# First attention of a two-layer block: the multiplication by the inverse row sums on VectorE instead of GpSimd

## The chip, the core and the metric

The kernel runs on one core of a Trainium2 chip. The metric is the time of one execution on the device in microseconds (us). Before the change it is 2395.6 us, the median of three runs (2392.69 to 2395.85). Five engines work side by side, each with its own queue that it takes in order: TensorE (PE; PEld is its loading of weights), VectorE (DVE), ScalarE (ACT), GpSimd (POOL) and SyncE (SP), which here only issues DMAs. They wait for each other by semaphores.

## What is computed

One sequence of 2048 tokens of 256 features passes a cross attention, a spiking feed-forward network, a second cross attention with a network of its own, and a quantised feed-forward network. The change touches the first attention alone: 16 heads of 64 features, 1597 keys from the context (and 4 further ones, done elsewhere in the kernel), softmax over the keys.

```python
def _attention(q_in, k_in, v_in):
    q = _split_heads(q_in)
    k = _split_heads(k_in)
    v = _split_heads(v_in)
    s = jnp.einsum('bhid,bhjd->bhij', q, k) * SCALE
    p = jax.nn.softmax(s, axis=-1)
    o = jnp.einsum('bhij,bhjd->bhid', p, v)
    return _merge_heads(o)
```

## The kernel before

Both attentions come from one function, `attention`; the first is called with two heads at a time (`hp=2`, so `own_sum` is true): 8 pairs of heads ("groups") by 4 blocks of 512 queries give N = 32 blocks. A block works on 13 chunks of 128 keys. For each chunk TensorE makes scores in PSUM (lines 974 and 965), ScalarE takes the exponential into a ring of five buffers `probs` (1127, and 1125 for the last chunk, in which both heads are merged into one tile), and TensorE multiplies by the values (987).

Three further threads run through a block.

- *Looks.* The softmax needs a shift, the negative row maximum. While block n is computed, TensorE makes plain scores of block n + 1 in 32 pieces (935), VectorE reduces each to its maximum (1055) and, after 16 and after 32 pieces, to the shifts (1059). TensorE turns the shifts into a row (944), ScalarE copies the row beside the queries (1109), and only then can the next block's scores begin. The pieces go through three PSUM banks.
- *Row sums.* The exponentials of a block are added up chunk by chunk, on GpSimd for even chunks (794 for five adds, 792 for the two halves of the merged chunk) and on VectorE for odd ones (794, five adds). VectorE joins both sums in the next block, after look 3 (1066); TensorE spreads them over partitions (995), ScalarE copies them (1134), and SyncE sends them through memory into a compact form.
- *Inverse and apply.* After look 20 of the next block VectorE takes the reciprocals (821). SyncE sends them to memory (826) and back, spread over 128 partitions, into `recip` (830). Then `apply` multiplies the unnormalised result of the previous block, which ScalarE has copied into `attn` (1149), by `recip`, in place: one operation of 128 partitions x 512 float32 elements (837). It waits for `recip_in` (the DMA) and `out_copied` (ScalarE's copy).

No planner sets the order; each engine's sequence is written out. On VectorE `whole_block(n, last)` goes through the 32 looks k of the next block and puts the join, the reciprocals and the adds between them at fixed k. On GpSimd a loop runs the seven adds of a block, with `apply` after the fifth (`APPLY_AFTER = 4`). SyncE's queue, in the first three blocks of a group, also loads the next group's queries, keys and values, one load per two chunks of values finished; `spread_inverse` stands between these loads.

The last block has no looks to do for a next one (`final`): VectorE goes through the same k without reductions. The multiplication of the very last block is left to `tail.pool`, which runs in the next stage.

Of the kernel before, what the change touches and what calls it, by code (L numbers as in the profile page):

```python
# [20 lines left out]
ALU = mybir.AluOpType  # L21
# [638 lines left out]
def attention(nc, mem, sem, name, hp, groups, passes, p1_rows, shift, scale, ring, attn, copies, rows, keep, next_loads=None):  # L660
# [17 lines left out]
    own_sum = hp == 2  # L678
# [5 lines left out]
    N = groups * BLOCKS  # L684
# [7 lines left out]

    TAIL_AT = {8: "spread"} if own_sum else {}
    JOIN_AT, INVERT_AT = 3, 20 if own_sum else 10
    APPLY_AFTER = 4
    ADDERS = 2
    PACED = 2
    ADDS = [len(range(a, KCH, ADDERS)) - 1 + (a == (KCH - 1) % ADDERS) for a in range(ADDERS)]
# [16 lines left out]
    def bank_of(kind, i):  # L715
        return banks[items.index((kind, i))]
# [26 lines left out]
    recip, compact, inverse = keep(f"{name}_recip", [P, BLK]), keep(f"{name}_compact", [P, hp, TPB]), keep(f"{name}_inverse", [P, hp, TPB])  # L743
    if own_sum:
        spread_sums = keep(f"{name}_spread_sums", [P, BLK])
    else:
        outs = keep(f"{name}_outs", [P, BLK])
    with ExitStack() as ctx:  # L748
# [12 lines left out]
        def s(n):  # L761
            return sem(f"{name}_{n}")
# [9 lines left out]
        out_copied = s("out_copied")  # L772
        sums_out, compact_in, inverted = s("sums_out"), s("compact_in"), s("inverted")
        inverse_out, recip_in, attn_done = s("inverse_out"), s("recip_in"), s("attn_done")
        block = ctx.enter_context(nc.Block())

        def add_chunk(engine, ops, a, k, n):

            c = min(a + ADDERS * (k + 1), KCH - 1)
            engine.wait_ge(probs_ready, n * NS + c + 2)  # L780
            if k == 0:

                engine.wait_ge(spread_ready, n + 1)
                first = probs[:, a % ring]
            else:
                engine.wait_ge(sums_added[a], n * ADDS[a] + ADDS[a] + k)
                first = sums[a]
            if c == merged:

                j = k - (ADDS[a] - 2)  # L790
                rows = slice(64 * j, 64 * j + rows_of(c, ORG))
                ops.tensor_tensor(sums[a][rows, j, :], sums[a][rows, j, :], probs[rows, c % ring, 0, :], ALU.add).then_inc(sums_added[a], 1)  # L792
            else:
                ops.tensor_tensor(sums[a][:], first if k == 0 else first[:], probs[:, c % ring], ALU.add).then_inc(sums_added[a], 1)  # L794
# [23 lines left out]
        def invert(dve, n):  # L818

            dve.wait_ge(compact_in, n * 16 + 16)  # L820
            nc.vector.reciprocal(inverse[:], compact[:]).then_inc(inverted, 1)
# [7 lines left out]
            for j in range(hp):  # L829
                sp.dma_start(recip[width * j:width * (j + 1), :], rows[1, j].partition_broadcast(width)).then_inc(recip_in, 16)  # L830

        def apply(pool, n):

            pool.wait_ge(recip_in, n * (16 * hp) + 16 * hp)
            pool.wait_ge(out_copied, n + 2)
            cols = slice(n * BLK, (n + 1) * BLK) if isinstance(n, int) else bass.ds(n * BLK, BLK)
            nc.gpsimd.tensor_tensor(attn[:, cols], attn[:, cols] if own_sum else outs[:], recip[:], ALU.mult).then_inc(attn_done, 1)  # L837

        @block.gpsimd
        def _(pool):  # L840
            if own_sum:
                nc.gpsimd.memset(vst[:, :, merged, :], 0.0).then_inc(prepared, 1)
                pool.wait_ge(prepared, 1)
                nc.gpsimd.memset(kst[shift:shift + 1, :, :, last_stack, :], 1.0).then_inc(prepared, 1)
                pool.wait_ge(prepared, 2)
                nc.gpsimd.memset(kst[shift:shift + 1, :, :, last_stack, keys:], 0.0).then_inc(ones_set, 1)
            else:
                nc.gpsimd.memset(kst[shift:shift + 1, :, :, last_stack, :], 1.0).then_inc(ones_set, 1)
            pool.wait_ge(ones_set, 1)
            if not own_sum:  # L850

                nc.gpsimd.memset(outs[:], 1.0).then_inc(prepared, 1)  # L852
                pool.wait_ge(prepared, 1)
                nc.gpsimd.memset(mem.w1[:], 0.0).then_inc(mem.w1_zeroed, 1)
                pool.wait_ge(mem.w1_zeroed, 1)

                pool.sem_inc(attn_done, 2)
                with pool.Fori(0, N - 1) as n:
                    apply(pool, n)
            if own_sum:  # L860

                for a in range(ADDERS):
                    nc.gpsimd.memset(sums[a][:], 1.0).then_inc(prepared, 1)
                pool.wait_ge(prepared, 4)

                pool.sem_inc(sums_added[0], ADDS[0])
                pool.sem_inc(attn_done, 2)
                for k in range(ADDS[0]):
                    add_chunk(pool, nc.gpsimd, 0, k, 0)
                with pool.Fori(0, N - 1) as n:  # L870
                    for k in range(ADDS[0]):
                        add_chunk(pool, nc.gpsimd, 0, k, n + 1)
                        if k == APPLY_AFTER:
                            apply(pool, n)

        @block.sync
        def _(sp):
# [170 lines left out]
        @block.vector  # L1048
        def _(dve):
            def reduce_look(k, m):  # L1050

                j, t, quarter = k // PER_HEAD, k // QUARTERS % TPB, k % QUARTERS
                bank = bank_of("look", k)
                dve.wait_ge(look_ready, m * UNITS + k + 1)
                nc.vector.tensor_reduce(peaks[:, j * TPB + t, quarter:quarter + 1], ps[:, bank, 0:PIECE], AX.X,  # L1055
                                        ALU.max).then_inc(look_reduced, 1)
                if k % PER_HEAD == PER_HEAD - 1:
                    dve.wait_ge(look_reduced, m * UNITS + k + 1)
                    nc.vector.tensor_reduce(shifts[:, j * TPB:(j + 1) * TPB], peaks[:, j * TPB:(j + 1) * TPB],
                                            AX.X, ALU.max, negate=True).then_inc(shifts_ready, 1)  # L1060

            def join(n):

                for a in range(ADDERS):
                    dve.wait_ge(sums_added[a], n * ADDS[a] + 2 * ADDS[a])
                nc.vector.tensor_tensor(sums[1][:], sums[0][:], sums[1][:], ALU.add).then_inc(sums_joined, 1)

            def whole_block(n, last=None, final=False):
                adds = 0
                for k in range(UNITS):  # L1070
                    if not final:
                        reduce_look(k, n + 1)
                    if last is not None and k == INVERT_AT:
                        invert(dve, last)
                    if own_sum and last is not None and k == JOIN_AT:
                        join(last)
                    if own_sum and adds < ADDS[1] and k >= UNITS * (1 + ADDERS * (adds + 1) + 1) // (NS - 1):
                        add_chunk(dve, nc.vector, 1, adds, n)
                        adds += 1
                if not own_sum:  # L1080

                    dve.wait_ge(values_done, n * KCH + 2 * KCH)
                    dve.wait_ge(attn_done, n + 2)
                    nc.vector.tensor_copy(outs[:], ps[:, O_BANK, :]).then_inc(out_copied, 1)
                for k in range(adds, ADDS[1] if own_sum else 0):
                    add_chunk(dve, nc.vector, 1, k, n)


            dve.sem_inc(out_copied, 1)
            for k in range(UNITS):  # L1090
                reduce_look(k, 0)
            if own_sum:

                dve.sem_inc(sums_added[1], ADDS[1])
                dve.sem_inc(sums_joined, 1)
            whole_block(0)
            with dve.Fori(0, N - 2) as n:
                whole_block(n + 1, n)
            whole_block(N - 1, N - 2, final=True)
            if own_sum:  # L1100
                join(N - 1)
# [76 lines left out]
        spread_inverse(sp, N - 1)  # L1178

    tail = Named()  # L1180
    tail.sp, tail.dve, tail.pool = last_rows, lambda dve: invert(dve, N - 1), lambda pool: apply(pool, N - 1)
    tail.done, tail.count = attn_done, N + 2
    return tail

# [726 lines left out]
def program(nc, I, out):  # L1911
    with ExitStack() as top:
# [64 lines left out]
        with ExitStack() as first:  # L1977

            qs = keep(first, "qs_attn0", [P, PAIRS, TOK])
            mem.attn0 = qs  # L1980
            mem.qs = qs[:].bitcast(BF16).rearrange("p g (s n) -> p g s n", s=2)
            mem.wo = keep(first, "wo", [P, PAIRS, D])
            mem.ipaT, mem.ipaU = keep(first, "ipaT", [P, TOK]), keep(first, "ipaU", [P, D])
            prologue(nc, I, S, mem, sem)
            tail = attention(nc, mem, sem, "a0", hp=2, groups=PAIRS, passes=[(0, P), (1, DH0 + 1)], p1_rows=P, shift=DH0,
                      scale=DH0 ** -0.5, ring=5, attn=qs[:].rearrange("p g n -> p (g n)"), copies=copies0, rows=S.rows[:, 0:2],
                      keep=lambda name, shape: keep(first, name, shape))
            first_ffn(nc, I, S, mem, sem, tail)
# [29 lines left out]
```

## Time and profile before

| | |
|---|---|
| median of three runs | 2395.6 us |
| the profiled execution by itself | 2390.07 us |
| its span, first to last instruction | 2388.3 us |
| busy share of the span: PE, DVE, ACT, POOL | 92%, 72%, 48%, 27% |
| mean granted TensorE clock | 0.959 of 2.4 GHz |
| GpSimd multiplications of the first attention (line 837) | 32, from 326.8 to 1246.3 us |

The page divides the span into 40 slices; in those of the first attention TensorE is busy for nine tenths or more and its clock is granted in full. Line numbers are those of the kernel before. A row of a timeline can hold several instructions that follow each other (x5); then its length is from the first one's start to the last one's end. What stands in brackets is the time that the engine was idle before it, and what ended that.

### The profile page before, as it was taken

The page shows a single profiled execution, that of the slowest core. Times are in us where ns is not written, and L with a number is a line of the kernel's source. Part 1 is how long each engine was busy: PE and PEld are TensorE (multiplying, and loading weights), DVE is VectorE, ACT ScalarE, POOL GpSimd, SP SyncE. Part 2 cuts the span into 40 slices and gives each one's busy share as a digit, 9 for nine tenths or more (in the row PEclk, how much of TensorE's full clock was granted, in tenths as well). Part 3 has the DMA queues.
Part 4 walks back from the last instruction along what each step waited for, and adds up shares of the span by engine and source line. Part 5 has one row for each costly group of instructions (what it writes and reads, how often), then busy time and mean ns, then how long its engine had stood idle before and what let it go on. Part 6 is the DMA issues. An engine that isn't in the chain of part 4 may idle for free. (4 is left out here: it accounts for less than half of the span.)

```text
span 2388.3 us, 50931 instructions
## 1 busy us (share of the span) xinstructions
PE 2195.6 (92%) x18996; PEld 1150.5 (48%) x18996; DVE 1729.4 (72%) x3192; ACT 1141.7 (48%) x1305; POOL 652.2 (27%) x353
## 2 busy tenths in 40 slices
PE   7999799999999999999989983999999999999927
PEld 4455344444444444455557651444444444446416
DVE  5635677777777777777734675898988989644494
ACT  1213255545554555555531220577777777822591
POOL 0000355555555555555531212000000000050000
PEclk9999799999999999999999995799999999999968
DMA  6430501111111111110010004500211200010001
GB/s 180 165 119 10 129 11 34 48 33 48 34 48 32 49 34 48 34 47 10 10 49 1 14 14 85 85 12 11 54 26 35 44 7 11 12 45 0 0 0 36
DMA packets 102141, 99.36 MB, mean 42 GB/s; under 512 B 45437, under 2 KB 78563, under 8 KB 101957
## 3 DMA queue, kind: packets, MB, share of 16 engines
q1 hardware_dynamic: 89958, 84.07, 13.9%
q10 hardware_dynamic: 11998, 12.51, 2.4%
q8 instruction: 156, 2.56, 0.5%
q14 instruction: 29, 0.23, 0.0%
HBM read 59.34 MB, written 24.62 MB: 35 GB/s over the span
## 5 line engine op out<-in xcount | busy, mean ns | idle before, releaser
L1055 DVE TENSOR_REDUCE a_peaks<-ps 128x1 f32<-128x400 f32 (+1 forms) x2048 | 1053.5, 568 | 216.3 <-PE ps L935 199.4
L1127 ACT ACTIVATE a_probs<-ps 128x1024 f32<-128x1024 f32 x800 | 795.4, 1022 | 553.2 <-PE ps L974 495.2
L935 PE MATMUL ps<-a_kst,a_qst 96*32 96x401 bf16 (+1 forms) x6144 | 726.0, 347 | 45.6 <-POOL a_outs L852 17.6
L974 PE MATMUL ps<-a_qst,a_kst 97*32 97x512 bf16 (+2 forms) x6336 | 760.5, 382 | 6.8 <-ACT a_probs L1127 2.0
L987 PE MATMUL ps<-a_probs,a_vst 128*64 128x512 f32 (+2 forms) x3328 | 666.7, 593 | 0.6 <-ACT a_probs L1127 0.6
L935 PEld LDWEIGHTS ps<-a_kst,a_qst 96*32 96x32 bf16 (+1 forms) x6144 | 266.1, 101 | 448.0 <-DVE a_peaks L1055 259.0
L974 PEld LDWEIGHTS ps<-a_qst,a_kst 97*32 97x32 bf16 (+2 forms) x6336 | 307.7, 104 | 250.7 <-issue 80.2
L794 POOL TENSOR_TENSOR a_sums<-a_sums,a_probs 128x1024 f32<-128x1024 f32 x128 | 315.5, 2465 | 240.8 <-ACT a_probs L1127 240.8
L987 PEld LDWEIGHTS ps<-a_probs,a_vst 128*64 128x64 f32 (+2 forms) x3328 | 193.0, 123 | 84.4 <-issue 37.2
L837 POOL TENSOR_TENSOR attn<-a_outs,a_recip 128x512 f32 (+1 forms) x16 | 20.5, 1279 | 614.8 <-DMA a_recip<-rows 614.8
L794 DVE TENSOR_TENSOR a_sums<-a_sums,a_probs 128x1024 f32<-128x1024 f32 x128 | 159.7, 1248 | 31.7 <-ACT a_probs L1127 31.7
L1109 ACT CAST a_qst<-ps 1x512 f32 (+1 forms) x128 | 73.8, 577 | 112.2 <-PE ps L944 87.8
L794 POOL TENSOR_TENSOR a_sums<-a_probs 128x1024 f32<-128x1024 f32 x32 | 75.5, 2358 | 175.0 <-PE ps L995 175.0
L1745 PE MATMUL ps<-downT_q,f_up 128*128 128x256 f32 x192 | 43.9, 394 | 54.3 <-DVE f_up L1892 54.3
L792 POOL TENSOR_TENSOR a_sums<-a_sums,a_probs 61x512 f32<-61x512 f32 x64 | 81.0, 1266 | 3.7 <-ACT a_probs L1125 1.1
L837 POOL TENSOR_TENSOR qs_attn<-qs_attn,a_recip 128x512 f32 (+1 forms) x32 | 63.0, 1970 | 45.4 <-DMA a_recip<-rows 45.3
L944 PEld LDWEIGHTS ps<-identb,a_shifts 128*64 128x64 bf16 (+1 forms) x512 | 38.6, 104 | 74.6 <-DVE a_peaks L1055 44.7
L1338 POOL TENSOR_TENSOR f_hT<-f_relu 128x512 f32<-128x512 f32 x32 | 34.5, 1077 | 134.8 <-ACT f_relu L1361 134.8
L1745 PEld LDWEIGHTS ps<-downT_q,f_up 128*128 128x128 f32 x192 | 38.1, 199 | 60.5 <-issue 55.1
L1296 PE MATMUL ps<-f_pjT,f_hT 128*128 128x256 f32 x256 | 56.3, 381 | 7.5 <-POOL f_hT L1338 7.5
L246 POOL MEMSET p_xnT<- 128x512 f32 x4 | 2.1, 524 | 214.2 <-DVE qs_attn L361 214.2
L1262 PE MATMUL ps<-wo,qs_attn 128*128 128x256 f32 x256 | 59.6, 388 | 0.9 <-PEq L748 0.9
(245 smaller groups left out, 1907.7 us busy)
## 6 DMA issues: line engine op xcount, KB each, us to landing
a_qst<-qs_attn SPq DMA_DIRECT2D x44, 256.0 KB
a_recip<-rows SPq DMA_DIRECT2D x64, 128.0 KB, 2.9
a_vst<-values SPq DMA_DIRECT2D x40, 192.0 KB
a_kst<-keys SPq DMA_DIRECT2D x36, 200.0 KB
keys<-ks SPq DMA_DIRECT2D x8, 800.0 KB, 3.4
values<-vs SPq DMA_DIRECT2D x12, 512.0 KB, 2.6
a_qst<-queries SPq DMA_DIRECT2D x18, 256.0 KB
a_recip<-rows SPq DMA_DIRECT2D x64, 64.0 KB, 2.0
```

The costliest lines, as they stand in the source:

```text
L792: ops.tensor_tensor(sums[a][rows, j, :], sums[a][rows, j, :], probs[rows, c % ring, 0, :], ALU.add).then_inc(sums_added[a], 1)
L794: ops.tensor_tensor(sums[a][:], first if k == 0 else first[:], probs[:, c % ring], ALU.add).then_inc(sums_added[a], 1)
L837: nc.gpsimd.tensor_tensor(attn[:, cols], attn[:, cols] if own_sum else outs[:], recip[:], ALU.mult).then_inc(attn_done, 1)
L935: ins = nc.tensor.matmul(ps[m0:m0 + narrow, bank, 0:PIECE], qst[0:p1_rows, par, j, 0, query:query + narrow], kst[0:p1_rows, par, j, 0, at: ...
L974: ins = nc.tensor.matmul(ps[m0:m1, S_BANKS + 2 * (st % 2) + q, :], kst[0:rows, par, j, stack, c * P + m0:c * P + m1], qst[0:rows, par, j, ...
L987: ins = nc.tensor.matmul(ps[width * j:width * (j + 1), O_BANK, :], vst[0:k, par, c, width * j:width * (j + 1)], probs[0:k, slot, 0 if c == ...
L1055: nc.vector.tensor_reduce(peaks[:, j * TPB + t, quarter:quarter + 1], ps[:, bank, 0:PIECE], AX.X, ALU.max).then_inc(look_reduced, 1)
L1109: nc.scalar.copy(qst[shift:shift + 1, par, j, last_stack, bass.ds(b * BLK, BLK)], ps[shift:shift + 1, bank, :]).then_inc(shifted, 1)
L1127: nc.scalar.activation(probs[0:k, st % ring], ps[0:k, S_BANKS + 2 * (st % 2):S_BANKS + 2 * (st % 2) + 2, :], ACT.Exp, scale=scale).then_in ...
L1262: nc.tensor.matmul(out, mem.attn0[:, p, cols], mem.wo[:, p, :], start=(p == 0), stop=False)
L1296: last = nc.tensor.matmul(ps[:, 6 + k, (t % 2) * D:(t % 2 + 1) * D], hT[:, f, t * P:(t + 1) * P], pjT[:, f, :], start=(f == 0), stop=(f == ...
L1745: last = nc.tensor.matmul(ps[:, u % 8, (t % 2) * D:(t % 2 + 1) * D], up[:, f, t * P:(t + 1) * P], mem.downT[:, f, :], start=(f == 0), stop ...
```

## The change

In the first attention `apply` for the previous block is issued by VectorE, after look 29 of 32 (`APPLY_AT = 29`), and no longer by GpSimd after its fifth add. The two waits go with it. The multiplication of the last block stays on GpSimd, and the second attention, which has its own loop on GpSimd, is as before. In the last block, which has no looks, the multiplication of the block before it stands on VectorE between that block's fourth and fifth add.

```diff
     JOIN_AT, INVERT_AT = 3, 20 if own_sum else 10
-    APPLY_AFTER = 4
+    APPLY_AT = 29
...
-        def apply(pool, n):
+        def apply(engine, ops, n):
-            pool.wait_ge(recip_in, n * (16 * hp) + 16 * hp)
-            pool.wait_ge(out_copied, n + 2)
+            engine.wait_ge(recip_in, n * (16 * hp) + 16 * hp)
+            engine.wait_ge(out_copied, n + 2)
             cols = slice(n * BLK, (n + 1) * BLK) if isinstance(n, int) else bass.ds(n * BLK, BLK)
-            nc.gpsimd.tensor_tensor(attn[:, cols], attn[:, cols] if own_sum else outs[:], recip[:], ALU.mult).then_inc(attn_done, 1)
+            ops.tensor_tensor(attn[:, cols], attn[:, cols] if own_sum else outs[:], recip[:], ALU.mult).then_inc(attn_done, 1)
...
                 with pool.Fori(0, N - 1) as n:
                     for k in range(ADDS[0]):
                         add_chunk(pool, nc.gpsimd, 0, k, n + 1)
-                        if k == APPLY_AFTER:
-                            apply(pool, n)
...
                     if own_sum and last is not None and k == JOIN_AT:
                         join(last)
+                    if own_sum and last is not None and k == APPLY_AT:
+                        apply(dve, nc.vector, last)
```

On VectorE, at the end of a block of the loop, the order before is as follows. `a_peaks` holds the maxima of the looks, `a_shifts` the shifts, `a_sums` the row sums; line numbers from 870 on are lower by two in the changed kernel.

```order
L1055 TENSOR_REDUCE a_peaks<-ps 128x1 [waits a0_look_ready]
L1054 REGISTER_ALU
L1055 TENSOR_REDUCE a_peaks<-ps 128x1 [waits a0_look_ready]
L1059 TENSOR_REDUCE a_shifts<-a_peaks 128x4 [waits a0_look_reduced]
L780 REGISTER_ALU
L786 REGISTER_ALU [waits a0_probs_ready]
L794 TENSOR_TENSOR a_sums<-a_sums,a_probs 128x1024 [waits a0_sums_added1]
```

Looks 30 and 31 and the shifts follow each other with nothing between them.

On VectorE, at the same place, the order now (`qs_attn` is `attn`, whose memory it shares with the queries):

```order
L1053 TENSOR_REDUCE a_peaks<-ps 128x1 [waits a0_look_ready]
L834 ISA
L837 ISA [waits a0_out_copied,a0_recip_in]
L837 TENSOR_TENSOR qs_attn<-qs_attn,a_recip 128x512
L1052 REGISTER_ALU
L1053 TENSOR_REDUCE a_peaks<-ps 128x1 [waits a0_look_ready]
L1052 REGISTER_ALU
L1053 TENSOR_REDUCE a_peaks<-ps 128x1 [waits a0_look_ready]
L1057 TENSOR_REDUCE a_shifts<-a_peaks 128x4 [waits a0_look_reduced]
```

The multiplication and its two waits have come between look 29 and looks 30 and 31, ahead of the block's last shifts.

On GpSimd, in the loop, the same piece as a difference between the two programs:

```order
 L786 REGISTER_ALU
 L794 TENSOR_TENSOR a_sums<-a_sums,a_probs 128x1024
-L834 ISA
-L837 ISA
-L837 TENSOR_TENSOR qs_attn<-qs_attn,a_recip 128x512
 L780 REGISTER_ALU
 L786 REGISTER_ALU
```

The merged adds of a block now follow its fifth add directly.

## Rows read from the trace of the kernel before

**Rows 1.** One block: length, then PE, PEld, DVE, ACT, POOL busy us (instructions), clock, DMA

```profile
803.95:833.51 29.56, 29.40 (x230) 14.38 (x228) 23.56 (x41) 15.09 (x18) 15.94 (x9) 1.00 0.16 45
```

**Rows 2.** Timeline of VectorE, end of that block: start, us, instruction, [idle before]

```profile
824.78 0.57 DVE L1055 TENSOR_REDUCE a_peaks<-ps 128x1 f32<-128x400 f32 x1
...
829.94 2.49 DVE L1055 TENSOR_REDUCE a_peaks<-ps 128x1 f32<-128x400 f32 x5
832.47 0.17 DVE L1059 TENSOR_REDUCE a_shifts<-a_peaks 128x4 bf16<-128x16 f32 x1
833.51 1.25 DVE L794 TENSOR_TENSOR a_sums<-a_sums,a_probs 128x1024 f32<-128x1024 f32 x1 [0.87 <-ACT a_probs L1127]
837.66 2.27 DVE L1055 TENSOR_REDUCE a_peaks<-ps 128x1 f32<-128x400 f32 x4 [2.90 <-PE ps L935]
```

**Rows 3.** Timeline of TensorE at the same place

```profile
832.01 1.03 PE L987 MATMUL ps<-a_probs,a_vst 128*64 128x512 f32 x4
832.87 0.22 PE L944 MATMUL ps<-identb,a_shifts 128*64 128x128 bf16 x1
...
834.66 1.06 PE L974 MATMUL ps<-a_qst,a_kst 128*64 128x512 bf16 x8
```

**Rows 4.** Timeline of ScalarE at the same place

```profile
833.41 0.58 ACT L1109 CAST a_qst<-ps 1x512 f32 x1
834.01 0.60 ACT L1125 ACTIVATE a_probs<-ps 128x512 f32<-128x512 f32 x1
```

**Rows 5.** Timeline of GpSimd at the same place

```profile
831.31 2.37 POOL L794 TENSOR_TENSOR a_sums<-a_sums,a_probs 128x1024 f32<-128x1024 f32 x1 [2.42 <-ACT a_probs L1127]
833.63 2.26 POOL L837 TENSOR_TENSOR qs_attn<-qs_attn,a_recip 128x512 f32 x1
```

**Rows 6.** Timeline of VectorE, last block of the attention and the stage behind it

```profile
1197.96 3.29 DVE L794 TENSOR_TENSOR a_sums<-a_probs 128x1024 f32<-128x1024 f32 x1 [2.40 <-ACT a_probs L1127]
...
1403.38 1.52 DVE L1442 SCALAR_TENSOR_TENSOR f_count<-f_member,f_count 128x512 f32<-128x512 f32 x1
...
1407.11 0.69 DVE L1442 SCALAR_TENSOR_TENSOR f_count<-f_member,f_count 128x512 f32<-128x512 f32 x1
```

**Rows 7.** Timeline of GpSimd at the places of the group before

```profile
1197.81 2.36 POOL L794 TENSOR_TENSOR a_sums<-a_probs 128x1024 f32<-128x1024 f32 x1 [3.51 <-PE ps L995]
...
1403.32 1.04 POOL L1338 TENSOR_TENSOR f_hT<-f_relu 128x512 f32<-128x512 f32 x1 [26.50 <-ACT f_relu L1361]
...
1407.16 1.54 POOL L1338 TENSOR_TENSOR f_hT<-f_relu 128x512 f32<-128x512 f32 x1 [0.63 <-ACT f_relu L1361]
```

**Rows 8.** Waits from 300 to 1240 us: in total, times, longest

```profile
POOL qs_attn L837 <- DMA a_recip<-rows: 17.2, 8, 3.1
...
DVE a_sums L1066 <- POOL a_sums L792: 9.2, 5, 3.7
```

**Rows 9.** Timeline of GpSimd in a block in which the reciprocals land late

```profile
656.94 1.27 POOL L837 TENSOR_TENSOR qs_attn<-qs_attn,a_recip 128x512 f32 x1 [3.10 <-DMA a_recip<-rows]
```

**Rows 10.** Timeline of VectorE: the two joins of the last block

```profile
1194.33 1.23 DVE L1066 TENSOR_TENSOR a_sums<-a_sums 128x1024 f32<-128x1024 f32 x1 [3.73 <-POOL a_sums L792]
...
1218.21 1.23 DVE L1066 TENSOR_TENSOR a_sums<-a_sums 128x1024 f32<-128x1024 f32 x1 [3.71 <-POOL a_sums L792]
```

**Rows 11.** Timeline of TensorE: two waits after the last block

```profile
1219.58 1.97 PE L995 MATMUL ps<-a_sums,ones 128*64 128x512 f32 x4 [4.13 <-DVE a_sums L1066]
...
1399.36 2.34 PE L1285 MATMUL ps<-f_xnT,f_fcT 128*128 128x512 f32 x3 [2.19 <-issue]
```

**Rows 12.** Stretches of TensorE: length, busy us (instructions), granted clock, DMA share, GB/s

```profile
1219.03:1225.86 6.83, 5.34 (x12) 0.50 0.32 89
...
1399.94:1403.35 3.41, 3.41 (x6) 0.50 0.38 120
...
1244.40:1247.00 2.60, 0.11 (x2) 1.00 0.27 91
1247.00:1254.00 7.00, 7.00 (x37) 1.00 0.00 0
```

More of the change, by code:

```diff
@@ L858, in _ @@
                 with pool.Fori(0, N - 1) as n:
-                    apply(pool, n)
+                    apply(pool, nc.gpsimd, n)
             if own_sum:
@@ L872, in _ @@
                         add_chunk(pool, nc.gpsimd, 0, k, n + 1)
-                        if k == APPLY_AFTER:
-                            apply(pool, n)
         @block.sync
@@ L1180, in attention @@
     tail = Named()
-    tail.sp, tail.dve, tail.pool = last_rows, lambda dve: invert(dve, N - 1), lambda pool: apply(pool, N - 1)
+    tail.sp, tail.dve, tail.pool = last_rows, lambda dve: invert(dve, N - 1), lambda pool: apply(pool, nc.gpsimd, N - 1)
     tail.done, tail.count = attn_done, N + 2
```

## The prediction

> **What bounds the kernel now.** I first read the page's 40 slices for the stages, then one block of the first attention, then who waits for whom inside that block, engine by engine. In a block of 29.56 us TensorE is busy for 29.40 us at the full granted clock, VectorE for 23.56 and GpSimd for 15.94 [rows 1]. So TensorE bounds the stage, and GpSimd, from which work is taken, is the least loaded of the three. The question is therefore only what the new place on VectorE does to TensorE.
>
> The reader should see how tight the end of a block is. VectorE's last five look reductions run back to back from 829.94; one by itself takes 0.57 us, so they are (2.49 - 0.57) / 4 = 0.48 us apart; the third is number 29, so number 30 starts at 831.38. The shifts follow at 832.47 and end at 832.64 [rows 2]. TensorE has its values matmuls queued until then and starts the turn of the shifts at 832.87 [rows 3], 0.23 us after the shifts, for this very result. ScalarE then copies the shift row without a pause (833.41), runs the last, merged exponential (834.01 to 834.61) [rows 4], and only that frees the bank into which TensorE writes the next block's first scores at 834.66 [rows 3]. VectorE is idle for 0.87 and 2.90 us, but all of it after the shifts [rows 2]. TensorE takes its instructions in order: while the turn waits, nothing else goes.
>
> **What the change does there.** By the order of instructions, the multiplication with its two waits now stands between reduction 29 and reduction 30. Whatever it takes, its waits included, delays reductions 30 and 31, the shifts, the turn and so TensorE. Queued behind it on VectorE are also the last add of the block and the next block's looks; these have the idle 0.87 and 2.90 us and wait for TensorE anyway. No DMA is moved: the reciprocals are fetched by the same SyncE queue as before.
>
> *Bare cost.* A two-input operation of 512 float32 elements takes 0.69 us on VectorE (1407.11 in [rows 6]); with the 0.09 us that neighbours overlap (0.57 against 0.48) it adds 0.60. On GpSimd the same multiplication takes 1.27 us when it runs alone [rows 9]. The Trainium skill, GPSIMD Engine Reference, section 4.1 Engine selection, sends elementwise work on a tile to VectorE, GpSimd being about twice as slow with two inputs. That speaks for the change, and these two durations agree with it; but it prices the instruction, not the place.
>
> *The two engines shut each other out.* At 1403.32 GpSimd starts a multiplication of 1.04 us, and a VectorE operation of 512 elements started 0.06 us later takes 1.52 instead of 0.69: it ends 0.54 us after GpSimd's end. At 1197.81 GpSimd starts an add of 2.36 us; VectorE's add, 0.15 us later, takes 3.29 instead of the 1.25 of 833.51 [rows 2, 6, 7]. The other way round, at 1407.11 VectorE is 0.05 us ahead, keeps its 0.69, and GpSimd takes 1.54. So with inputs in SBUF on both sides, whoever comes first makes the other wait to its end. Reductions that read PSUM are untouched: those of [rows 2] keep their 0.48 us step beside GpSimd's add of [rows 5]. The Trainium skill, GPSIMD Engine Reference, section 1 Specifications, says that GpSimd's SBUF interfaces are shared with VectorE and that contention comes with VectorE instructions of two SBUF inputs, as these rows show; it is the rule against this change.
>
> Now the place: GpSimd's fifth add of a block starts at 831.31 and runs to 833.68 [rows 5]. VectorE would start the multiplication at 831.38, 0.07 us after it. Both times hang on the same block of TensorE and repeat from block to block. So I take it that GpSimd comes first: the multiplication ends at 833.68 + 0.54 = 834.22, and reduction 30 starts 0.09 earlier, at 834.13 instead of 831.38. That is 2.75 us per block, where the bare cost is 0.60. These are the two ends; I take the upper one, since a lag of 0.06 lost and only a lead of 0.05 won.
>
> *The reciprocals.* GpSimd ran the multiplication right behind that same add, so its waits for the reciprocals show how often they land later than the add ends: 8 of the 31, 17.2 us in total, 3.1 the longest [rows 8]; one such place is 656.94 [rows 9]. On GpSimd these waits cost almost nothing, for nothing urgent stood behind them. On VectorE reductions 30 and 31 stand behind them, and each goes on top: 17.2 us, plus 0.69 - 0.54 = 0.15 each, since an operation released by a DMA has its full length ahead, together 1.2.
>
> *Sum for VectorE.* 30 blocks (the first has no predecessor; the last has no looks) x 2.75 = 82.5; + 17.2 + 1.2 = 100.9 us. Of each delay a part is hidden by the 0.23 us between shifts and turn and by ScalarE's being busy to the start of the row copy. The bounds are 0 and 0.23; I take 0.12, for the weight load before the turn needs about half: 30 x 0.12 = 3.6. Left on TensorE: **97.3 us**.
>
> *TensorE's clock.* TensorE now idles once per block. After the wait of 4.13 us [rows 11] the granted clock stood at 0.50, which is 1.2 GHz, for 6.83 us, with TensorE busy for 5.34 of them [rows 12]: half of that, 2.67 us, is lost. After a wait of 2.19 us [rows 11] it fell for 3.41 us, all busy [rows 12]: 1.70 lost. But a pause at 1244.40 to 1247.00, in which TensorE was busy for 0.11 of 2.60 us, was not followed by a fall [rows 12]. In the eight late blocks TensorE waits on average 2.75 + 0.15 + 17.2 / 8 - 0.12 = 4.9 us, near the first case: 8 x 2.67 = 21.4. In the other 22 it waits 2.6 us, which lies between what fell and what did not. The bounds are 0 and 22 x 1.70 = 37.4; I take half, 18.7. Together **40.1 us**.
>
> *What is given back.* VectorE's join of the sums waited for GpSimd in 5 places, 9.2 us in total [rows 8]; two of these, 3.73 and 3.71, lie in the last block [rows 10]. The other three, 9.2 - 7.4 = 1.8 us, followed GpSimd's late multiplications and go. At the last one, before the final spread for which TensorE waits 4.13 us [rows 11], GpSimd's multiplication of some 2.25 us (2.26 in [rows 5]) goes out of the way; but VectorE's own last add now stands behind the multiplication, so the gain is between 0 and 2.2, and I take 1.0. Together **-2.8 us**.
>
> Total: 97.3 + 40.1 - 2.8 = **+134.6 us**. The profiled execution took 2390.1 us by itself (span 2388.3), which gives 2524.7; it lies 5.5 us under the median of the runs, 2395.6, for which I forecast **2530 us**.
>
> **The rivals.**
> 1. *The clock stays up.* A pause of 2.60 us left it alone once [rows 12]. Then 97.3 - 2.8 = +94.5: 2490. Against it stand the two falls after 2.19 and 4.13 us.
> 2. *VectorE comes first.* The two starts are 0.07 us apart; if the dispatch of GpSimd's add counts, not its start, VectorE wins, GpSimd's add is late instead and does no harm, as the merged adds wait for the last exponential. Then 22 blocks cost 0.60 - 0.12 = 0.48, or 10.6; the eight late ones 8 x (2.75 + 0.15 - 0.12) + 17.2 = 39.4; clock 21.4; -2.8: +68.6, or 2464. The row with a lag of 0.06 speaks against it.
> 3. *Not slower: the delay vanishes in VectorE's idle time.* This would need TensorE to do without the shifts for as long as VectorE is idle afterwards, 0.87 + 2.90 = 3.77 us. A delay under that costs nothing, and what remains is the gain, 1.8 + 2.2 = 4.0 us: 2392. The point from which it decides is 3.77: the 22 blocks at 2.75 stay below, the late ones with their 5.05 on VectorE do not, unless their reciprocals also land sooner. The order of TensorE and the row copy that follows the turn at once speak against it. The Trainium skill's rule to give elementwise work to VectorE would, taken alone, come out here.
> 4. *The change does not do what it says.* The order of instructions shows the multiplication on VectorE in the loop and in the last block, and gone from GpSimd there; no chance of its own.
>
> **How the numbers follow.** My forecast has 0.66, the clock that stays up 0.14, VectorE first 0.13, the hidden delay 0.04; the 0.03 left is for more than the forecast's upper end. The forecast itself runs from 97.3 + 21.4 - 2.8 = +115.9 (2512, no falls in the 22) to +153.3 (2549, falls in all), with some 3.5 us around it for the hiding (30 x 0.12). The range that holds 8 in 10 goes down to rival 2 and up to the forecast's end and that slack: 2464 to 2553. A measurement of this kernel tells about 0.2%, 4.8 us, from no change. Slower by more: 0.96; within: 0.01; faster: 0.03, both from rival 3.
>
> **What would show it.** In the changed profile: the multiplication on VectorE takes some 2.8 us in most blocks (0.69 if rival 2 holds), and ends 0.54 us after GpSimd's fifth add; in eight blocks VectorE is idle before it, released by the DMA of the reciprocals; TensorE's turn waits for the shifts by 2.6 us and, in the eight, by 4 to 6; granted clocks of 0.5 in the first attention; GpSimd's merged adds begin without a wait for the DMA; everything after the attention is as long as before. I am wrong if TensorE's turn starts as soon after its values matmuls as now, or if VectorE runs the multiplication beside GpSimd's add at full speed.

## The result, and the profile after

| | before | after |
|---|---|---|
| median of four runs, us | 2394.2 | 2518.0 |
| lowest and highest, us | 2392.7 to 2395.9 | 2512.0 to 2520.7 |
| the profiled execution, us | 2390.1 | 2512.0 |
| VectorE multiplications of the first attention, us in all | - | 62.4 |
| TensorE's turn waits for the shifts, us in all | - | 89.7 |
| stretches of its block loop at 1.2 GHz | 0 | 21 |

The ratio is 1.0515 [1.0496, 1.0534]: 123.8 us slower, where 134.6 were forecast. In the changed code between lines 870 and 1074, line numbers are two lower than before: the looks' reduction is L1053, the shifts L1057, the turn L942.

The page of after shows three things at once: TensorE is busy for a smaller share, the slices of the attention have lost their row of nines in PE, and the multiplication stands on VectorE with 2011 ns where one by itself takes 690. PEclk still reads nine there: a slice is 63 us long and hides falls of a few microseconds. (The columns: busy us, mean ns of one, idle time before it and its releaser.)

```profile
PE 2234.7 (89%) x18996; PEld 1194.8 (48%) x18996; DVE 1790.2 (71%) x3223; ACT 1142.4 (46%) x1305; POOL 593.6 (24%) x322
...
PE   7998998989989899989998997599999999999936
...
PEclk9998899999999999999999999599999999999978
...
L837 DVE TENSOR_TENSOR qs_attn<-qs_attn,a_recip 128x512 f32 (+1 forms) x31 | 62.4, 2011 | 41.1 <-DMA a_recip<-rows 41.1
```

One ordinary block of after, from turn to turn, and two stretches with a low granted clock, in the columns of [rows 1]:

```profile
327.87:359.98 32.11, 29.58 (x229) 14.33 (x229) 26.25 (x43) 15.11 (x17) 14.72 (x7) 1.00 0.04 10
361.14:364.55 3.41, 3.41 (x15) 2.05 (x14) 0.02 (x1) 1.09 (x2) 2.52 (x2) 0.51 0.02 5
425.90:432.80 6.90, 5.08 (x22) 2.99 (x24) 2.96 (x5) 1.17 (x2) 2.52 (x2) 0.51 0.00 2
```

Against 29.56 us in [rows 1], the block has 32.11, and TensorE is busy for as long as before (29.58 against 29.40): the 2.5 us are a pause. Where it comes from is read at the end of this block, as in [rows 2 to 5]. VectorE:

```profile
355.46 0.56 DVE L1053 TENSOR_REDUCE a_peaks<-ps 128x1 f32<-128x400 f32 x1
355.94 2.82 DVE L837 TENSOR_TENSOR qs_attn<-qs_attn,a_recip 128x512 f32 x1
358.68 1.04 DVE L1053 TENSOR_REDUCE a_peaks<-ps 128x1 f32<-128x400 f32 x2
359.75 0.17 DVE L1057 TENSOR_REDUCE a_shifts<-a_peaks 128x4 bf16<-128x16 f32 x1
359.94 1.23 DVE L794 TENSOR_TENSOR a_sums<-a_sums,a_probs 128x1024 f32<-128x1024 f32 x1
```

GpSimd:

```profile
355.86 2.35 POOL L794 TENSOR_TENSOR a_sums<-a_sums,a_probs 128x1024 f32<-128x1024 f32 x1 [2.42 <-ACT a_probs L1127]
361.87 2.60 POOL L792 TENSOR_TENSOR a_sums<-a_sums,a_probs 61x512 f32<-61x512 f32 x2 [3.67 <-ACT a_probs L1125]
```

TensorE:

```profile
356.55 1.02 PE L985 MATMUL ps<-a_probs,a_vst 128*64 128x512 f32 x4
359.98 0.30 PE L942 MATMUL ps<-identb,a_shifts 128*64 128x128 bf16 x2 [2.40 <-DVE a_shifts L1057]
...
361.77 2.08 PE L972 MATMUL ps<-a_qst,a_kst 128*64 128x512 bf16 x8
```

ScalarE:

```profile
360.51 0.58 ACT L1109 CAST a_qst<-ps 1x512 f32 x1 [2.58 <-PE ps L942]
361.12 0.60 ACT L1125 ACTIVATE a_probs<-ps 128x512 f32<-128x512 f32 x1
```

Read the four in order of time. GpSimd's fifth add starts at 355.86 and ends at 358.21. VectorE starts the multiplication 0.08 us behind it and ends it at 358.76, 0.55 us after the add's end. Look 30 follows at 358.68, that is 2.74 us behind the multiplication's start, and the shifts end at 359.92. The turn starts 0.06 us later, after a wait of 2.40 us; in [rows 2, 3] 0.23 us lay between the two. ScalarE, without a pause in [rows 4], now waits 2.58 us for the turn. VectorE has no idle time left in front of its last add.

A block in which the reciprocals land late looks otherwise. VectorE:

```profile
425.80 0.69 DVE L837 TENSOR_TENSOR qs_attn<-qs_attn,a_recip 128x512 f32 x1 [4.25 <-DMA a_recip<-rows]
426.41 1.05 DVE L1053 TENSOR_REDUCE a_peaks<-ps 128x1 f32<-128x400 f32 x2
```

TensorE:

```profile
427.72 0.32 PE L942 MATMUL ps<-identb,a_shifts 128*64 128x128 bf16 x1 [4.60 <-DVE a_shifts L1057]
```

Here GpSimd's add is long over when the data land, the multiplication has its full speed (0.69), and the wait for the DMA itself is what TensorE pays. The waits of the whole stage, 280 to 1360 us, answer to [rows 8] (in total, times, longest):

```profile
PE ps L942 <- DVE a_shifts L1057: 89.7, 30, 5.2
...
DVE qs_attn L837 <- DMA a_recip<-rows: 41.1, 12, 4.9
...
DVE a_sums L1064 <- POOL a_sums L792: 5.1, 2, 3.9
```

Going through the 30 blocks: 18 are like the first one (multiplication 2.67 to 2.84 us), and in the other 12 VectorE is idle until the DMA has landed. Of these 41.1 us the part beyond the end of GpSimd's add is 15.7 us, in ten blocks; the rest lies beside the add and would have been lost anyway. Of the 18 ordinary blocks nine have a period of about 32.1 us and nine one of about 33.5: in the nine longer ones the clock had fallen to 1.2 GHz for 3.41 us behind the turn before, as in the second row of the stretches above. The 18 turns of these blocks themselves waited 2.34 to 2.51 us; a fall followed nine of them, and none the other nine.

### The profile page after: what moved, and what is told of

Same layout as the page of the kernel before. It is cut to its first block and busy times, and to the rows that moved or that the text cites. A ratio compares the mean times of both kernels' runs of the same rounds, so it can differ in the third digit from the quotient of the medians.

```text
span 2510.0 us, 50929 instructions
## 1 busy us (share of the span) xinstructions
PE 2234.7 (89%) x18996; PEld 1194.8 (48%) x18996; DVE 1790.2 (71%) x3223; ACT 1142.4 (46%) x1305; POOL 593.6 (24%) x322
## 3 DMA queue, kind: packets, MB, share of 16 engines
q8 instruction: 156, 2.56, 0.4%
## 5 line engine op out<-in xcount | busy, mean ns | idle before, releaser
L1053 DVE TENSOR_REDUCE a_peaks<-ps 128x1 f32<-128x400 f32 (+1 forms) x2048 | 1055.2, 567 | 267.4 <-PE ps L933 250.4
L972 PE MATMUL ps<-a_qst,a_kst 97*32 97x512 bf16 (+2 forms) x6336 | 788.5, 387 | 3.8 <-ACT a_probs L1127 2.0
L933 PE MATMUL ps<-a_kst,a_qst 96*32 96x401 bf16 (+1 forms) x6144 | 739.5, 347 | 42.5 <-POOL a_outs L852 17.6
L985 PE MATMUL ps<-a_probs,a_vst 128*64 128x512 f32 (+2 forms) x3328 | 695.6, 605 | 0.6 <-ACT a_probs L1127 0.6
L933 PEld LDWEIGHTS ps<-a_kst,a_qst 96*32 96x32 bf16 (+1 forms) x6144 | 275.9, 100 | 436.4 <-DVE a_peaks L1053 253.9
L972 PEld LDWEIGHTS ps<-a_qst,a_kst 97*32 97x32 bf16 (+2 forms) x6336 | 329.8, 105 | 247.6 <-issue 83.6
L985 PEld LDWEIGHTS ps<-a_probs,a_vst 128*64 128x64 f32 (+2 forms) x3328 | 214.1, 126 | 79.5 <-issue 31.8
L942 PE MATMUL ps<-identb,a_shifts 128*64 128x128 bf16 (+1 forms) x512 | 53.5, 231 | 98.8 <-DVE a_shifts L1057 92.1
L942 PEld LDWEIGHTS ps<-identb,a_shifts 128*64 128x64 bf16 (+1 forms) x512 | 37.5, 107 | 172.1 <-DVE a_shifts L1057 90.7
L837 DVE TENSOR_TENSOR qs_attn<-qs_attn,a_recip 128x512 f32 (+1 forms) x31 | 62.4, 2011 | 41.1 <-DMA a_recip<-rows 41.1
```

The source lines that it names most:

```text
L837: ops.tensor_tensor(attn[:, cols], attn[:, cols] if own_sum else outs[:], recip[:], ALU.mult).then_inc(attn_done, 1)
L933: ins = nc.tensor.matmul(ps[m0:m0 + narrow, bank, 0:PIECE], qst[0:p1_rows, par, j, 0, query:query + narrow], kst[0:p1_rows, par, j, 0, at: ...
L942: ins = nc.tensor.matmul(ps[shift:P, bank, t * P:(t + 1) * P], shifts[:, i * TPB + t:i * TPB + t + 1].to_broadcast([P, P - shift]), mem.id ...
L972: ins = nc.tensor.matmul(ps[m0:m1, S_BANKS + 2 * (st % 2) + q, :], kst[0:rows, par, j, stack, c * P + m0:c * P + m1], qst[0:rows, par, j, ...
L985: ins = nc.tensor.matmul(ps[width * j:width * (j + 1), O_BANK, :], vst[0:k, par, c, width * j:width * (j + 1)], probs[0:k, slot, 0 if c == ...
```

## The experiments

Two causes were in dispute with the clock on top: the shutting-out of VectorE by GpSimd's add, and the waits for the reciprocals; and behind both the claim that only the *place*, ahead of the shifts, makes them cost anything.

**1. The same multiplication, behind the shifts.** VectorE is idle there ([rows 2]).

```diff
-    APPLY_AT = 29
+    APPLY_AT = 31
```

> The multiplication stays on VectorE, but behind look 31 and the shifts instead of behind look 29. Theory (it is the place ahead of the shifts that costs: TensorE's turn waits for whatever stands there): the turn starts 0.2 us after its values matmuls again, the multiplication, still held up by GpSimd's fifth add, lies in VectorE's idle time, and only the latest reciprocals reach past it: 2388 to 2402 us. Rival (VectorE is loaded enough that the 0.6 us cost wherever it stands): 30 x 0.6 = 18 us more than before, 2412 or above.

Measured: 2395.6 us, ratio 1.0012 [0.9999, 1.0024]. VectorE:

```profile
362.98 0.17 DVE L1057 TENSOR_REDUCE a_shifts<-a_peaks 128x4 bf16<-128x16 f32 x1
363.27 1.46 DVE L837 TENSOR_TENSOR qs_attn<-qs_attn,a_recip 128x512 f32 x1
```

GpSimd at the same place:

```profile
361.81 2.36 POOL L794 TENSOR_TENSOR a_sums<-a_sums,a_probs 128x1024 f32<-128x1024 f32 x1 [2.42 <-ACT a_probs L1127]
```

In ordinary blocks the multiplication is still held up to 0.55 us behind the add's end, and VectorE still waits for the DMA, by up to 4.0 us. But the turn again starts 0.23 us after the shifts in all 30 blocks, and the clock doesn't fall in any. So neither wait costs much by itself: nearly the whole 5% is the place. What is left in the profile's loop, 3.7 us, is nearly all in six blocks, late ones or those right after one, each 0.5 to 0.8 us longer; the times alone don't tell it from nothing.

**2. Earlier reciprocals, same place.** SyncE sends the inverses out one load sooner.

```diff
-            FETCH_AFTER, SPREAD_AFTER = (1, 4) if own_sum else (0, 2)
+            FETCH_AFTER, SPREAD_AFTER = (1, 3) if own_sum else (0, 2)
```

> The changed kernel, with SyncE sending the inverse back one load earlier (after the fourth place of a block instead of the fifth). Theory (most of the loss is GpSimd's fifth add in every block, the late reciprocals are a part): the waits of VectorE for the DMA, 17 us beyond GpSimd's add and 0.15 each, go, with some of the long falls of the clock: 2485 to 2500 us, the ordinary blocks still 2.5 us longer than before. Rival (the late reciprocals make most of the loss): 2440 or less.

Measured: 2489.2 us, ratio 1.0405 [1.0378, 1.0433], 97.7 us over the kernel before, where the kernel after has 123.8. VectorE's waits for the DMA shrink from 41.1 us to 1.8, the turn waits by about 2.40 us in all 30 blocks, and the long falls of the clock are gone; 21 short ones remain. The waits of the stage, 280 to 1360 us:

```profile
PE ps L942 <- DVE a_shifts L1057: 72.5, 30, 2.5
...
DVE qs_attn L837 <- DMA a_recip<-rows: 1.8, 5, 0.7
```

This is the price of the shutting-out with its falls, alone. The profile's loop adds up: 30 x 2.56 us of period and 21 x 1.39 for the falls (33.51 - 32.12, the two kinds of block above) make 106, less 2 to 4 us of other gains, against 102.4. (The profiled execution took 2504.6 us; some 12 us of what it has over before lie ahead of the loop, in code that is unchanged.)

**3. GpSimd comes second.** A GpSimd operation of 32 elements, whose result nobody uses, stands ahead of the fifth add and waits for the same exponential. The add then starts just behind VectorE.

```diff
+        lag = sb("lag", [P, 32])
...
+                        if k == 4:
+                            pool.wait_ge(probs_ready, (n + 1) * NS + 12)
+                            nc.gpsimd.tensor_tensor(lag[:], mem.ones[:, 0:32], mem.ones[:, 32:64], ALU.mult).then_inc(ones_set, 1)
                         add_chunk(pool, nc.gpsimd, 0, k, n + 1)
```

> The changed kernel, with a multiplication of 32 elements on GpSimd ahead of its fifth add, released by the same exponential, so that the add starts some 0.2 us later, behind VectorE's multiplication. Theory (whoever starts first shuts the other out): VectorE's multiplication takes 0.7 to 1.1 us instead of 2.8 in the ordinary blocks, these lose 0.5 to 0.9 us instead of 2.56, falls of the clock go there, the late blocks stay: 2455 to 2475 us. Rival (VectorE's part is slow at this place whatever GpSimd does): 2505 or more.

Measured: 2469.1 us, ratio 1.033 [1.0294, 1.0365]. VectorE:

```profile
354.50 0.68 DVE L838 TENSOR_TENSOR qs_attn<-qs_attn,a_recip 128x512 f32 x1
355.10 1.05 DVE L1057 TENSOR_REDUCE a_peaks<-ps 128x1 f32<-128x400 f32 x2
```

GpSimd:

```profile
354.34 0.25 POOL L875 TENSOR_TENSOR a_lag<-ones 128x32 f32<-128x32 f32 x1 [2.34 <-ACT a_probs L1131]
354.55 2.85 POOL L795 TENSOR_TENSOR a_sums<-a_sums,a_probs 128x1024 f32<-128x1024 f32 x1
```

TensorE:

```profile
356.41 0.30 PE L946 MATMUL ps<-identb,a_shifts 128*64 128x128 bf16 x2 [0.26 <-DVE a_shifts L1061]
```

With 0.05 us of lead VectorE takes 0.68 instead of 2.82 us, GpSimd's add 2.85 instead of 2.35, the turn waits 0.26 and the block has 29.98 us, 0.42 more than before. Nothing else was changed in it, so the 2.1 us are the shutting-out and its order. This is rival 2 of the prediction, made on purpose; its 2464 us are near this run. VectorE still waits for late reciprocals, 42.3 us in all; that is the rest. (The added lines shift this kernel's line numbers by up to four.)

**4. The reciprocals' wait alone.** The kernel before, in which VectorE only waits for the reciprocals behind look 29; GpSimd multiplies.

```diff
+    WAIT_AT = 29
...
+                    if own_sum and last is not None and not final and k == WAIT_AT:
+                        dve.wait_ge(recip_in, last * (16 * hp) + 16 * hp)
```

> The kernel before, with the multiplication on GpSimd as it was; VectorE only waits for the reciprocals behind look 29 and multiplies nothing. Theory: only the blocks whose reciprocals land after look 29 lose, 12 of 30, about 40 us together, and falls of the clock add 8 to 18: 2438 to 2456 us; the other 18 blocks stay at 29.56 us. Rival (a wait alone is hidden, the port is all): within 5 us of before, 2394.

Measured: 2442.5 us, ratio 1.0214 [1.0185, 1.0243]. Its waits, 280 to 1360 us:

```profile
DVE a_peaks L1056 <- DMA a_recip<-rows: 40.8, 12, 5.1
PE ps L945 <- DVE a_shifts L1060: 38.1, 12, 4.9
```

All 12 waits reach TensorE, and seven falls of the clock (three long, four short) follow in the loop. These 51 us are more than the 26 by which experiment 2 is faster than after, since here the wait isn't covered by the multiplication's own delay: the two causes overlap in the same blocks, and their single prices (2489 and 2442) must not be added.

**5. Behind the shifts, with earlier reciprocals; and the kernel before with the latter alone.** The first is the kernel after with both edits of experiments 1 and 2, the second the kernel before with that of experiment 2.

> Multiplication on VectorE behind look 31 and the shifts, and the inverse sent back one load earlier. Theory: what the first run at this place still lost (0.5 to 0.8 us in six blocks whose reciprocals were late) goes, and the joins that waited for GpSimd's late multiplications (1.8 us) and 1 us before the last spread are gained: 0 to 6 us less than before, ratio 0.9975 to 1.000. Rival (sending the inverse earlier delays the next group's loads): above 1.002.

> The kernel before, multiplication on GpSimd, with the inverse sent back one load earlier. Theory: the late reciprocals cost it only the 1.8 us of three joins that waited for GpSimd: 0 to 3 us less than before, ratio 0.9985 to 1.0005. Rival (late reciprocals were a hidden cost of the kernel before too): 10 us less or more.

Measured: 2388.9 us, ratio 0.998 [0.9971, 0.9989], and 2392.0 us, ratio 0.9992 [0.9983, 1.0001]. The first beats the kernel before as well as the kernel after: in its profile the blocks n = 8, 12 and 20 (blocks are counted from 0, by the one whose result is multiplied), where the join used to wait for GpSimd's late multiplication, are 0.6 to 0.9 us shorter, and no block is longer. But the second, with GpSimd multiplying, shows the same three blocks shorter by as much: this gain is the earlier reciprocals'. What moving the work earns by itself is the difference between the two. Their runs, eleven each on one chip, are 2.9 us apart in the mean (95%: 1.2 to 4.7). The profiles explain about 1 us of it, 0.3 in the loop and 0.7 before the final spread, where TensorE waits 3.48 us and not 4.15; the rest stays open. So the work can be taken from GpSimd at a small profit; the kernel after put it at a point where it hurts.

**6. Between the adds.** The multiplication stands behind look 27, where GpSimd is idle between its fourth and fifth add, with the earlier reciprocals of experiment 2.

```diff
-    APPLY_AT = 29
+    APPLY_AT = 27
```

> Multiplication on VectorE behind look 27 instead of 29, with the inverse sent back one load earlier. Theory (GpSimd's add shuts VectorE out, and the late reciprocals are a second, separate cost): at this place, some 0.9 us earlier, GpSimd is between its fourth and fifth add, so the multiplication takes 0.7 us, the blocks lose 0.4 to 0.6 us each, no falls of the clock: 10 to 20 us more than before (2402 to 2412). Rival (anything ahead of the shifts costs 2.5 us and falls): 90 us more, as in the run with the earlier inverse alone.

Measured: 2437.8 us, ratio 1.0181 [1.0162, 1.0201]: 44 us, a miss by 24. VectorE in a bad block:

```profile
445.91 0.56 DVE L1053 TENSOR_REDUCE a_peaks<-ps 128x1 f32<-128x400 f32 x1
447.43 2.73 DVE L837 TENSOR_TENSOR qs_attn<-qs_attn,a_recip 128x512 f32 x1 [0.95 <-DMA a_recip<-rows]
```

GpSimd:

```profile
447.27 2.34 POOL L794 TENSOR_TENSOR a_sums<-a_sums,a_probs 128x1024 f32<-128x1024 f32 x1 [2.42 <-ACT a_probs L1127]
```

TensorE:

```profile
450.70 0.55 PE L933 MATMUL ps<-a_kst,a_qst 128*64 128x400 bf16 x2 [3.17 <-DVE a_peaks L1053]
```

I had assumed that reciprocals fetched one load sooner are always there at look 27. They are not: here 0.95 us of waiting carries VectorE from the gap into the next add, which it meets 0.16 us too late. Eight blocks were shut out so, at 3.5 to 6.0 us each with the falls, 40.6 us in the profile's loop; the other 22 cost 0.54 each. (Together that is 52.5 us, more than the 44 of the median: the profiled execution took 2443.9 us.) TensorE now pays at a look and not at the turn: it can't write the next look before VectorE has reduced the one in that bank.

**7. Both remedies at the old place.** The edits of experiments 2 and 3 together.

> The changed kernel, multiplication behind look 29, with both remedies: a small GpSimd operation that lets VectorE go first, and the inverse sent back one load earlier. Theory (two separate costs, and falls of the clock that follow from them): only the bare cost is left, 0.42 us in 30 blocks, less some 3 us gained: 8 to 16 us more than before, no falls of the clock in the blocks. Rival (a third cost is hidden behind these two): 25 us more or above.

Measured: 2422.2 us, ratio 1.0132 [1.0109, 1.0154]: 28 us, a miss by 12. In 25 blocks VectorE comes first and takes 0.68 us. In four it waits for the DMA by 0.2 to 0.8 us and then comes second; in one more, n = 26, it needn't wait and still starts 0.11 us behind, as in experiment 3. (The profiled execution took 2415.8 us; the four range from there to 2428.4.) SyncE's queue in an ordinary block and in the first of the four:

```profile
379.42 0.36 SPq L827 DMA_DIRECT2D rows<-a_inverse  x1
381.26 1.11 SPq L831 DMA_DIRECT2D a_recip<-rows  x2
...
408.56 0.50 SPq L807 DMA_DIRECT2D a_kst<-keys  x1
409.30 0.40 SPq L827 DMA_DIRECT2D rows<-a_inverse  x1
412.94 1.11 SPq L831 DMA_DIRECT2D a_recip<-rows  x2
```

The inverses are 4 KB. Their write, on which the fetch of the reciprocals waits, takes 1.84 us from issue to next issue in the ordinary block, and 3.64 right behind a key load of 200 KB. In six blocks that load was issued 0.74 us ahead, and the write took 2.53 to 3.64 us; the three longest of these make three of the four late blocks. In the other 24 blocks it took 1.55 to 2.79. The fourth late block, n = 29, has no load ahead of it.

**8. The inverses ahead of that load.** Experiments 7 and 6 again, with SPREAD_AFTER = 2.

```diff
-            FETCH_AFTER, SPREAD_AFTER = (1, 3) if own_sum else (0, 2)
+            FETCH_AFTER, SPREAD_AFTER = (1, 2) if own_sum else (0, 2)
```

> As the run before with the small GpSimd operation and the earlier fetch of the reciprocals, but the inverse row sums now leave one load sooner still, ahead of the 200-KB key load and not behind it. In that run (2422.2 us, ratio 1.0132) the write of the inverses was issued 0.74 us behind a key load in a late block and the reciprocals' fetch was issued 3.6 us later, where an ordinary block shows 1.8; four blocks then started the multiplication 0.2 to 0.8 us behind GpSimd's add and were shut out. If the write's place behind the load is the cause (theory): those four blocks keep 0.68 us, 30 blocks cost 0.42 each = 12.6, at most two stray blocks of 2 to 4 us remain: +12 to +20 us, ratio 1.005 to 1.0085. If the shutting-out in those blocks has another cause (rival): +25 to +32 us as before, ratio 1.010 or more. If the later loads run late instead, the blocks in which a group of heads changes grow by over 1 us each.

> As the run with the multiplication behind look 27, between GpSimd's adds (2437.8 us, ratio 1.0181), with the write of the inverses one load sooner, ahead of the key load. There eight or nine blocks started the multiplication late, in 0.08 to 0.64 us behind the next add, took 2.2 to 2.8 us, and cost 3.5 to 6 us each with the falls of the clock; the other 21 cost 0.43. Theory, the late landing behind a key load is the cause: these blocks join the others, 30 x 0.43 = 12.9, with up to two strays: +12 to +22 us, ratio 1.005 to 1.009. Rival, the place is bad in itself: +35 us or more, ratio over 1.014.

Measured: 2413.7 us, ratio 1.0091 [1.0074, 1.0108], or 21.5 us, for the old place with GpSimd second; and 2425.6 us, ratio 1.0124 [1.0096, 1.0152], or 33.4 us, between the adds. Both are better than with the inverses behind the load, and both lie between what theory and rival gave. In the first, 27 blocks keep 0.68 us; of the late blocks of experiment 7, n = 3 alone is still late, and two others lose the race (n = 13 and, once more, 26). One of them, VectorE:

```profile
723.86 2.89 DVE L838 TENSOR_TENSOR qs_attn<-qs_attn,a_recip 128x512 f32 x1
```

GpSimd:

```profile
723.84 2.36 POOL L795 TENSOR_TENSOR a_sums<-a_sums,a_probs 128x1024 f32<-128x1024 f32 x1
```

Here 0.02 us decide over 2.2 us. In the second, five blocks are shut out, three of them others than in experiment 6, and its four executions spread from 2413.8 to 2432.6 us. So the load ahead of the inverses was one cause of the late landing: in the six blocks that had it, the write now takes 1.56 to 2.92 us in the first of these kernels. But the landing scatters by a microsecond or more in any case, and at both places that is enough to lose the race now and then. What makes it scatter, the runs don't show.

## Why the prediction was right, and where its sizes were off

- *TensorE bounds the stage, and the place behind look 29 lies on its path.* Shown by experiment 1: the same instruction two looks later costs 0.1%.
- *GpSimd comes first and VectorE waits to its end.* 2.75 us were forecast from a lag of 0.07; it is 2.74 with a lag of 0.08 in 16 of the 18 ordinary blocks (2.69 and 2.59 in two with a lag of 0.13 and 0.23), and experiment 3 turns it round. The Trainium skill, SBUF — State Buffer, section SBUF: two separate sides, describes the shared ports of these two engines as a lock that whoever starts first holds for its whole instruction. The traces agree: in all runs 0.02 us behind or more lost, and 0.04 us ahead or more won. At 0.01 us the trace no longer tells who was first: in the last block of three runs VectorE starts that much behind and wins. In the first kernel of experiment 5:

```profile
1213.38 0.68 DVE L837 TENSOR_TENSOR qs_attn<-qs_attn,a_recip 128x512 f32<-128x512 f32 x1
```

GpSimd:

```profile
1213.37 2.92 POOL L794 TENSOR_TENSOR a_sums<-a_sums,a_probs 128x1024 f32<-128x1024 f32 x1 [1.00 <-ACT a_probs L1127]
```

- *The reciprocals.* 17.2 us beyond the add's end and 1.2 for the multiplication's full length were forecast, 18.4 in all, from GpSimd's waits; 15.7 and 1.4 came, 17.1 in all. The count was off: 12 blocks, not eight, show a wait. In two of them the data land within the add, which shows because VectorE looks 2.3 us sooner than GpSimd did ([rows 2, 5]: 831.38 against 833.63); in two more they land 0.2 and 0.4 us behind its end. And the turn was to wait 4 to 6 us in the late blocks: it waits 4.4 to 5.2 in six of them and 2.4 to 3.2 in the other six.
- *Hidden part.* 0.12 us per block were taken between 0 and 0.23; it is 0.18 (0.23 us between shifts and turn before, 0.05 to 0.06 now; 0.15 in the last seven blocks). TensorE's own delay is thus 89.7 us of turn waits plus 30 x 0.16 by which the period grows beyond the wait (2.56 against 2.40), 94.5 us; 97.3 were forecast.
- *The clock: this is the term that was mis-sized.* "Together 40.1 us" came from eight long falls at 2.67 and half of 22 short ones at 1.70. It was 15 short falls at 1.39 (33.51 - 32.12) and six long ones at about 2.1, what four of these blocks took beyond wait and delay (in the other two, 1.9 and 2.6, it is mixed with the pauses below): 20.9 + 12.6 = 33.5 us. The long falls came as forecast where the turn waits near 4.9 us, but that is the six blocks with 4.4 to 5.2, not eight. I had put the loss at half of TensorE's busy time in the stretch; half of the 3.41 and 5.08 us above is 1.70 and 2.54, so some of it was taken up elsewhere in the block. Where, I haven't shown. That half of the ordinary blocks would fall was a choice in the middle between two rows; nine of 18 did, which is luck and not insight.
- *Given back.* Joins 1.8 forecast; the first kernel of experiment 5, with the same blocks free of other changes, shows 2.1 (n = 8, 12, 20); in after, too, no join in the loop waits for GpSimd any more. Before the final spread 1.0 was forecast, and 0.9 came: TensorE waits 3.27 us where [rows 11] have 4.13. VectorE in the last block of after, where its own add stands behind the multiplication as the prediction said:

```profile
1333.67 2.86 DVE L837 TENSOR_TENSOR qs_attn<-qs_attn,a_recip 128x512 f32<-128x512 f32 x1
1336.46 2.29 DVE L794 TENSOR_TENSOR a_sums<-a_sums,a_probs 128x1024 f32<-128x1024 f32 x1
1339.90 1.23 DVE L1064 TENSOR_TENSOR a_sums<-a_sums 128x1024 f32<-128x1024 f32 x1 [1.15 <-POOL a_sums L792]
```

TensorE behind it:

```profile
1341.28 1.98 PE L993 MATMUL ps<-a_sums,ones 128*64 128x512 f32 x4 [3.27 <-DVE a_sums L1064]
```

- *A gain that the prediction did not see.* In the kernel before, TensorE pauses twice between groups of heads for no reason that the profile shows, the first time by 1.11 us. TensorE before:

```profile
509.07 0.36 PE L935 MATMUL ps<-a_kst,a_qst 128*64 128x400 bf16 x2 [1.11 <-issue]
```

The other is 1.36 us, at 748.57. Both are gone in after, for a reason that the runs don't show: its only TensorE pauses of over 0.3 us in the loop are the 30 turns. That is worth about 2.2 us.

The sum: 94.5 + 33.5 - 2.1 - 2.2 = 123.7 for the loop, where the 30 block periods, with the fall behind the last turn, give 123.3; with -0.9 at the end and -0.7 ahead of the loop the span grew by 121.7 us. Of the 12.7 us by which the forecast for the profiled execution was too high (134.6 against 121.9), 6.6 are the clock, 2.8 TensorE's delay and 2.2 the pauses; the rest is small.

The rivals. That the clock stays up fell with 21 stretches at 1.2 GHz. That VectorE comes first happened in no block of after, and needed experiment 3. That VectorE's idle time hides the delay fell at the place, as argued, and holds two looks later (experiment 1). The Trainium skill's rule for elementwise work (GPSIMD Engine Reference, section 4.1 Engine selection) is right on the instruction, 0.68 us against 1.27; the time followed the rule only in experiment 5, where the order of the engines let it.

## What to carry to other kernels

Before work is moved to a faster engine, look at what stands behind it in that engine's order: here 2.7 us that VectorE has to spare cost 2.56 ahead of the result that TensorE waits for, and next to nothing two looks later. Where VectorE and GpSimd both read two inputs from SBUF, compare their start times: 0.02 us decided over 2.2 us here. And prefer a place where losing the race does no harm to one where it is won by a hair. A wait for a DMA that was free on an engine with slack is priced anew when it moves to one without, and a pause of the bounding engine is priced with the clock that may follow it.

## What the runs showed of the hardware that was not expected

- The same TensorE wait of 2.40 us was followed by 3.41 us at 1.2 GHz in nine ordinary blocks of after and by no fall in the other nine. In experiment 2 a wait of that length stands in all 30 blocks, and 21 falls follow. The clock's answer to one wait can't be read from that wait alone.
- A fall costs less than half of its busy time: 1.39 us for 3.41, and about 2.1 for the long ones.
- VectorE's multiplication of 128x512, shut out by a GpSimd add of 128x1024, ends 0.55 us after that add in every such block of these runs (0.56 in a few), whether it came 0.02 us or 2.12 us behind its start.
- A write of 4 KB, issued 0.74 us behind a load of 200 KB on the same queue, took 2.53 to 3.64 us in the six such blocks of experiment 7, and 1.55 to 2.79 in the other 24; in the same six it took 1.56 to 2.92 with the load behind it (experiment 8).
